# Attention in a language model tower: one power for both layer norms, the gather behind it, and the low-rank product ahead of the scores

## The chip, the cores and the metric

The kernel runs on one core of a Trainium2 chip. The metric is the device time in microseconds of one execution. The profile is of one execution; its engines are TensorE (PE, with its weight loads PEld), VectorE (DVE), ScalarE (ACT), GpSimd (POOL) and the queues that issue DMAs (SP and others).

## The reference

A tower of one block over 2 x 2048 token numbers, width 256, all in fp32:

```python
h = base_weight[x] + lora_A[x] @ lora_B * 2.0            # vocabulary 50257, rank 8
# attention on layernorm(h): linear attention with a causal state, 8 heads of 32
o = chunked_linear_attn(q, k, v)                         # (q k^T masked) v + q state
denom = max(|sum(q * cumsum(k))|, 1.0)
o = rmsnorm(o / denom, norm_w)                           # per head, eps 1e-5
h = h + o @ Wo.T
# MLP on layernorm(h): 256 -> 768 -> 256, weights quantised to 4 bits in blocks of 32,
# activations to 16 bits by one largest value over the whole tensor, sigmoid to 16 bits
h = h + ffn(layernorm(h))
```

Two things of it matter here. The two layer norms need (variance + 1e-5)^-0.5, one value per token. The division by denom and the head norm are one factor: o / denom / sqrt(mean(o^2) / denom^2 + eps) is o * (mean(o^2) + eps * denom^2)^-0.5, eight values per token. The kernel has denom as a 33rd column of each head's output.

## The kernel before, in words

The 4096 tokens are 32 tiles of 128 tokens, which take turns from the two sequences. The first half of the program is the attention part, the second the MLP, in which every activation is quantised by a largest value over all tokens, so that the two halves meet at one point. The change touches the attention part alone.

The attention part is a software pipeline written by hand. Each engine has a function iteration(g, u), for step i = 4g + u, in which work for several tiles stands: in step i, tile i+2 has its low-rank rows turned, tile i+1 is embedded and normed, tile i is projected to q, k and v, tile i-1 has its scores, tile i-2 its output and state, tile i-3 its head norm, output projection and second layer norm's sums, tile i-4 the second norm's product. run_pipeline (line 378) runs steps -2 to 7 as straight code, 8 to 23 as a loop of four steps, and 24 to 36 as straight code. Engines run their own instructions in order; between them semaphores stand (tile_wait, line 363). So an instruction that waits holds up all behind it on its engine.

**GpSimd** (line 594) does per step: the index copy for the next base gather (L600), the power of the first layer norm for tile i+1 (L608, x^-0.5 of one element per token), the state add of tile i-2 (L616, 264 elements), the power of the head norm (L620, eight elements), the power of the second layer norm for tile i-3 (L631, one element), one gather of low-rank rows (gather_lora, L580) and one gather of base rows (gather, L567), each for a tile four or more steps ahead. One step in four also copies four indices (L576).

**VectorE** (line 1166) does per step: o times its head norm (L1173), h = base row + low-rank product (L1181), bn_stats of h (norm_sums, L1132), the second norm's product of tile i-4 (normed, L1147), bn_aggr and variance + eps of tile i+1 (norm_stats, L1139 and L1141), the low part of o (low_part, L1153), half of the masked scores (L1205), the first norm's product (L1147 again), the other half of the masked scores (L1205), then a piece of the preparation of the MLP's weights (L1085 or L1093) or, in one step of four, the split of the low-rank rows (L970 to L978), the head norm's three small instructions (L1235 denominators, L1237 sums of squares, L1240 their sum), the low part of the normed x (L1153), h2 (L1253), its bn_stats (L1132), the largest value of the second normed rows (L1262), bn_aggr and variance + eps of tile i-3.

Because two-part f16 arithmetic stands in for fp32, every normed tile is split: TensorE transposes it (L1649 for x, L1640 for the second norm, L1595 for o), ScalarE copies the high part as f16 (helper at L672), and VectorE subtracts to get the low part (L1153). The projections use both (L1493 and L1494 the high part, L1497 the low part; L1512 to L1516 for q; L1665 for the output).

**TensorE** per step: projections of k and v (L1493 to L1497), q (L1512 to L1516), four score products (L1534, scores(0)), the low-rank product (L1561, lora_term), the other four score products (L1534, scores(1)), transposes of k (L1572), of the low-rank rows (L1583) and of o (L1595), the output (L1605, and L1620 with the masked scores), the new state (L1613), transposes L1640 and L1649, and the output projection (L1665).

## Time and profile before

| what | us |
| --- | --- |
| runs, device time | 607.77, 616.49, 617.31; median 616.49 |
| the profiled execution, device time | 607.71 |
| its span, from the first to the last instruction | 606.0 |
| attention part with what leads to it | up to about 320 |
| MLP part | about 320 to 606 |
| TensorE busy | 547.4 (90% of the span) |
| VectorE busy | 446.1 (74%) |
| ScalarE busy | 346.6 (57%) |
| GpSimd busy | 222.9 (37%) |

The granted TensorE clock is at its upper level (2.4 GHz) in the attention loop and behind it, and below it in the first 70 us. A duration in the trace is from an instruction's start to its end; instructions of one engine overlap a little, so the distance of two starts is often shorter than the first one's duration. An idle time is named by what ended it. GpSimd's spans are rough, and its distances of starts are the safer figures.

### The profile page before, as it was taken

How to read it: one execution, taken by the hardware profiler on the slowest of the kernel's cores; microseconds unless marked ns; L12 is line 12 of the kernel's file. 1: busy time of each engine (PE TensorE's matmuls, PEld its weight loads, DVE VectorE, ACT ScalarE, POOL GpSimd, SP SyncE). 2: the span in 40 equal slices, each digit the busy share in tenths (PEclk: the TensorE clock that was granted, in tenths of full speed). 3: DMA queues.
4: the chain of work that ended last, by engine and by line, in shares of the span. 5: the costliest groups of instructions: out<-in, count | busy, mean ns of one | idle time of the engine just before them, and what ended most of it. 6: DMA issues, size and time to landing. Idle time of an engine off the chain costs nothing.

```text
span 606.0 us, 11781 instructions
## 1 busy us (share of the span) xinstructions
PE 547.4 (90%) x3943; PEld 353.9 (58%) x3943; DVE 446.1 (74%) x908; ACT 346.6 (57%) x586; POOL 222.9 (37%) x286
## 2 busy tenths in 40 slices
PE   3588789999999999999878999998998999979997
PEld 2255567767777767777753444443333444448886
DVE  6556888888888888888763555579999899945542
ACT  1332345444454545455444555599997777769870
POOL 6523557766667666554420000034554000000000
PEclk8667999999999999999999999999999999999999
DMA  3500001111111011110000000000000000022533
GB/s 96 182 11 11 28 27 37 30 34 35 27 35 35 27 35 36 28 36 19 18 28 2 0 0 0 0 0 1 1 0 1 0 1 0 0 69 76 168 125 119
DMA packets 18993, 20.86 MB, mean 34 GB/s; under 512 B 2704, under 2 KB 17680, under 8 KB 18960
## 3 DMA queue, kind: packets, MB, share of 16 engines
q1 hardware_dynamic: 16160, 16.01, 8.1%
q0 software_dynamic: 2560, 4.33, 2.9%
q8 instruction: 18, 0.29, 0.2%
q14 instruction: 15, 0.12, 0.1%
q10 hardware_dynamic: 240, 0.10, 0.1%
HBM read 12.04 MB, written 8.39 MB: 34 GB/s over the span
## 4 chain that ended last, share of the span: by engine, by line
PE 39%; POOL 22%; issue 20%; DVE 15%; ACT 3%; POOLq 0%; DVEq 0%; DMA 0%; ACTq 0%
POOL onorm L620 5%; POOL big L580 4%; PE scores_ps L1688 3%; PE scores_ps L1693 3%; PE side_ps L1688 3%; PE side_ps L1693 3%; PE scores_ps L1689 3%; PE side_ps L1689 3%; POOL big L666 3%; POOL rstd L608 2%; DVE big L1205 2%; PE side_ps L1620 2%; POOL big L567 2%; PE side_ps L1777 2%; PE side_ps L1776 2%
## 5 line engine op out<-in xcount | busy, mean ns | idle before, releaser
L672 ACT ACTIVATE big<-side_ps 32x66 f32<-32x66 f32 (+4 forms) x265 | 81.7, 320 | 90.1 <-PE side_ps L1572 31.5
L672 ACT ACTIVATE quant<-big,scales 128x1536 int16<-128x1536 f32 (+3 forms) x52 | 75.6, 1464 | 13.2 <-DVE scales L955 13.2
L620 POOL TENSOR_TENSOR onorm<-meansq,minus_half 128x8 f32<-128x8 f32 x32 | 53.0, 1656 | 61.2 <-DVE meansq L1240 61.2
L672 ACT ACTIVATE big<-side_ps,scales 128x256 f32<-128x256 f32 x96 | 38.8, 472 | 61.1 <-PE side_ps L1497 59.8
L1620 PE MATMUL side_ps<-big 128*128 128x33 f32 x512 | 59.8, 272 | 0.0
L1620 PEld LDWEIGHTS side_ps<-big 128*128 128x128 f32 x512 | 59.7, 192 | 0.0
L1320 DVE TENSOR_REDUCE absmax<-big 128x1 f32<-128x1536 f32 (+1 forms) x32 | 55.9, 1749 | 2.5 <-DVE big L1380 1.6
L1147 DVE TENSOR_SCALAR big<-big,meanvar,rstd 128x256 f32<-128x256 f32 (+1 forms) x64 | 35.4, 553 | 12.7 <-POOL rstd L608 11.5
L1205 DVE TENSOR_TENSOR big<-scores_ps,xregion 128x512 f32<-128x512 f32 x64 | 43.4, 680 | 0.0
L1688 PE MATMUL scores_ps<-xregion,up_hi 128*128 (+1 forms) x96 | 36.5, 380 | 3.6 <-DVE up_absmax L1327 2.3
L1688 PE MATMUL side_ps<-xregion,up_hi 128*128 (+1 forms) x96 | 36.5, 380 | 2.8 <-DVE up_absmax L1327 2.8
L659 POOL TENSOR_SCALAR gate_hi<-quant 128x512 f32<-128x512 int16 x15 | 9.3, 617 | 79.9 <-ACT quant L672 77.6
L672 ACT ACTIVATE xregion<-quant 128x1536 f16<-128x1536 int16 (+3 forms) x27 | 32.8, 1214 | 7.7 <-PE side_ps L1782 3.9
L1689 PE MATMUL scores_ps<-xregion,up_lo 128*128 (+1 forms) x96 | 36.4, 379 | 0.0
L1689 PE MATMUL side_ps<-xregion,up_lo 128*128 (+1 forms) x96 | 36.4, 379 | 0.0
L1153 DVE SCALAR_TENSOR_TENSOR big<-side_ps,big 128x256 f16<-128x256 f32 x64 | 27.0, 423 | 11.5 <-ACT big L672 10.1
L580 POOL DMA_INDIRECT big<-in_L_tok_lora_A,lora_slot x32 | 33.0, 1031 | 6.8 <-issue 5.7
L567 POOL DMA_INDIRECT big<-in_L_tok_base_weight,idx_slot x32 | 30.7, 961 | 9.1 <-issue 8.8
L1534 PE MATMUL scores_ps<-big 32*128 32x128 f32 x512 | 33.6, 335 | 0.0
L1395 DVE TENSOR_TENSOR xregion<-quant,xregion 128x1536 f16<-128x1536 int16 x16 | 15.3, 957 | 24.0 <-ACT xregion L672 24.0
L1132 DVE BATCH_NORM_STATS2 stats<-big 128x6 f32<-128x256 f32 (+1 forms) x64 | 27.4, 427 | 7.0 <-DVE big L1181 0.5
L1497 PE MATMUL side_ps<-xregion,big 128*128 128x512 f16 x64 | 21.1, 413 | 9.9 <-DVE big L1153 9.7
(191 smaller groups left out, 1396.6 us busy)
## 6 DMA issues: line engine op xcount, KB each, us to landing
h_kept<-big SPq DMA_DIRECT2D x32, 128.0 KB, 1.7
xregion<-h_kept SPq DMA_DIRECT2D x8, 512.0 KB, 4.4
out_h<-xregion SPq DMA_DIRECT2D x16, 256.0 KB, 2.3
xregion<-in_L_ffn_w_up SPq DMA_DIRECT2D x1, 768.0 KB, 4.9
xregion<-in_L_ffn_w_gate SPq DMA_DIRECT2D x1, 768.0 KB, 6.7
xregion<-in_L_ffn_w_down SPq DMA_DIRECT2D x1, 768.0 KB, 8.6
big<-in_L_tok_lora_A,lora_slot POOLq DMA_INDIRECT x32, 2.4
big<-in_L_tok_base_weight,idx_slot POOLq DMA_INDIRECT x32, 2.7
```

The source lines that it names most:

```text
L567: pool.indirect_dma_start(base_ring[:, n], None, base, bass.IndirectOffsetOnAxis(ap=idx_slot[:, n:n + 1], axis=0)).then_inc(gathered[n], 16)
L580: pool.indirect_dma_start(lora_ring[:, u], None, lora_a, bass.IndirectOffsetOnAxis(ap=lora_slot[:, u:u + 1], axis=0)).then_inc(lora_gather ...
L620: pool.tensor_tensor(onorm[:, c % 2], meansq[:, c % 2], minus_half[:], ALU.pow).then_inc(onorm_ready, 1)
L672: return act.activation(dst, src, ACT.Copy, scale=scale)
L1147: dve.tensor_scalar(dst[:, c % 2:c % 2 + 1], h_all[:, at(g * GT + c, 1), :], meanvar[:, c % 2, which, 0:1], rstd[:, c % 2, which:which + 1 ...
L1205: dve.tensor_tensor(probs[:, (u - 1) % 2, r].rearrange("p r n t -> p r (n t)"), scores_ps[:, r, 0:NG * P], causal.rearrange("p (r n) -> p ...
L1320: dve.tensor_reduce(absmax[:, at(q * SLOTS + c, 1)], half_of(big, q, c), AX.X, ALU.max, apply_absolute_value=True).then_inc(done, 1)
L1534: last = pe.matmul(scores_ps[:, r, n * P:(n + 1) * P], qkt_ring[rows, (u - 1) % GT, NG + n], qkt_ring[rows, (u - 1) % GT, n], start=True, ...
L1620: last = pe.matmul(lo_bank[:, h * DV:(h + 1) * DV], probs[:, c % 2, h % HG, h // HG], v_ring[:, c % GT, h], start=False, stop=(h == H - 1) ...
L1688: pe.matmul(bank, hi[:, k, cols], xh[:, k, xs], start=(k == 0), stop=False)
L1689: pe.matmul(bank, lo[:, k, cols], xh[:, k, xs], start=False, stop=False)
L1693: last = pe.matmul(bank, hi[:, k, cols], xl[:, k, xs], start=False, stop=(k == KD - 1))
```

## The change

The same values are computed, but for roundings.

- One power for both layer norms. The variances of tile i+1 (first norm) and of tile i-4 (second norm) lie side by side in meanvar (meanvar_of), one VectorE instruction adds eps to both (norm_variances), and one GpSimd power of two elements gives both factors. norms_due says at the ends of the pipeline which of the two there is. The second norm's product, on VectorE, now stands right behind the first's.
- GpSimd's base gather stands right behind that power, ahead of the state add and the head norm's power; the low-rank gather stays behind the head norm's power. The state add waits in addition for xn_ready of tile i+1, the first norm's product.
- The head norm's denominators are clipped in place, in the 33rd column of the squares, and scaled by eps * 32; one row sum over all 33 columns then gives 32 times the old value. The factor 32^0.5 goes into the scale by which o is turned to f16 (O_TO_F16). The product L1240 and three small buffers are gone.
- TensorE's low-rank product (lora_term) stands ahead of scores(0), and not between scores(0) and scores(1).

```diff
--- before.py
+++ after.py
@@ -64,6 +64,7 @@
     GROUPS = TILES // GT
     GF = MF * GW
     HALF = GF // 2
+    O_TO_F16 = NORMED_TO_F16 * DH**0.5
     OT = D // P
     FILL = 2 * GT
@@ -368,6 +364,18 @@
             elif GT * g + c >= 0:
                 eng.wait_ge(s, min(GT * g + c + 1, TILES) * per)
+        def norms_due(g, u):
+            return slice(0 if due(g, u + 1) else 1, 2 if due(g, u - 4) else 1)
+        def norms_wait(eng, s, g, u):
+            eng.wait_ge(s, g * GT + (u + 2))
+        def meanvar_of(c, which):
+            return meanvar[:, (c + which) % 2, which]
         def slot_wait(eng, s, g, c, per):
             eng.wait_ge(s, g * per + (c // GT + 1) * per)
@@ -598,38 +606,33 @@
                     hold_on_constant(pool)
                     tile_wait(pool, h_ready, g, u)
                     pool.tensor_copy(idx_slot[:, u:u + 1], idx_by_slot[:, u, at(g + 1, 1)]).then_inc(slot_ready, 1)
-                c = u + 1
-                if due(g, c):
-                    tile_wait(pool, vareps_ready, g, c)
+                norms = norms_due(g, u)
+                if norms.start < norms.stop:
+                    norms_wait(pool, vareps_ready, g, u)
                     if fetch:
                         tile_wait(pool, slot_ready, g, u + GT)
-                    pool.tensor_tensor(rstd[:, c % 2, 0:1], vareps[:, c % 2, 0:1], minus_half[:, 0:1],
-                                       ALU.pow).then_inc(rstd_ready, 1)
+                    pool.tensor_tensor(rstd[:, (u + 1) % 2, norms], vareps[:, (u + 1) % 2, norms],
+                                       minus_half[:, norms], ALU.pow).then_inc(rstd_ready, 1)
+                if fetch:
+                    gather(u)
+                next_rows = u == 1 and due(g, 0) and due(g, 2 * GT)
                 c = u - 2
                 if due(g, c):
                     tile_wait(pool, state_kept, g, c)
+                    tile_wait(pool, xn_ready, g, u + 1)
                     pool.tensor_tensor(state[:, c % B], state[:, c % B], state_new[:, c % 2], ALU.add
                                        ).then_inc(state_ready, 1)
-                    tile_wait(pool, meansq_ready, g, c)
-                    pool.tensor_tensor(onorm[:, c % 2], meansq[:, c % 2], minus_half[:], ALU.pow
-                                       ).then_inc(onorm_ready, 1)
-                next_rows = u == 1 and due(g, 0) and due(g, 2 * GT)
                 if next_rows:
                     lora_slots(g + 2)
-                c = u - 3
-                if due(g, c):
-                    tile_wait(pool, vareps2_ready, g, c)
+                if due(g, c):
+                    tile_wait(pool, sumsq_ready, g, c)
                     if next_rows:
                         pool.wait_ge(lora_slots_ready, g + 3)
-                    pool.tensor_tensor(rstd[:, c % 2, 1:2], vareps[:, c % 2, 1:2], minus_half[:, 0:1],
-                                       ALU.pow).then_inc(rstd2_ready, 1)
+                    pool.tensor_tensor(onorm[:, c % 2], sumsq[:, c % 2], minus_half[:], ALU.pow
+                                       ).then_inc(onorm_ready, 1)
                 if fixed(g) and GT * g + u == -1:
                     gather(2)
                     gather(3)
@@ -642,8 +645,6 @@
                     gather_lora([u - 1])
                 elif u == 0 and due(g, -GT) and due(g, GT):
                     gather_lora([3])
-                if fetch:
-                    gather(u)
             run_pipeline(pool, iteration)
@@ -715,7 +716,7 @@
                 if due(g, c):
                     tile_wait(act, o_turned, g, c)
-                    copy(o_t[:, c % 2, 0], two_blocks(turn_bank), NORMED_TO_F16).then_inc(o_hi_ready, 1)
+                    copy(o_t[:, c % 2, 0], two_blocks(turn_bank), O_TO_F16).then_inc(o_hi_ready, 1)
                 c = u + 2
                 if due(g, c):
@@ -1132,26 +1133,35 @@
                 dve.bn_stats(stats6[:, which], h_all[:, at(g * GT + c, 1), :].rearrange("p o d -> p (o d)")
                              ).then_inc(done, 1)
-            def norm_stats(g, c, which, sums, first, second):
+            def norm_stats(g, c, which, sums, done):
                 hold_on_constant(dve)
                 tile_wait(dve, sums, g, c)
-                dve.bn_aggr(meanvar[:, c % 2, which], stats6[:, which]).then_inc(first, 1)
-                tile_wait(dve, first, g, c)
-                dve.tensor_scalar(vareps[:, c % 2, which:which + 1], meanvar[:, c % 2, which, 1:2], NORM_EPS,
-                                  None, ALU.add).then_inc(second, 1)
-            def normed(g, c, which, dst, ready, done):
-                tile_wait(dve, ready, g, c)
+                dve.bn_aggr(meanvar_of(c, which), stats6[:, which]).then_inc(done, 1)
+            def norm_variances(g, u):
+                norms = norms_due(g, u)
+                if norms.start < norms.stop:
+                    if norms.start == 0:
+                        tile_wait(dve, meanvar_done, g, u + 1)
+                    if norms.stop == 2:
+                        tile_wait(dve, meanvar2_done, g, u - 4)
+                    dve.tensor_scalar(vareps[:, (u + 1) % 2, norms], meanvar[:, (u + 1) % 2, norms, 1], NORM_EPS,
+                                      None, ALU.add).then_inc(vareps_ready, 1)
+            def normed(g, u, which, dst, done):
+                c = u - 4 if which else u + 1
+                norms_wait(dve, rstd_ready, g, u)
                 dve.tensor_scalar(dst[:, c % 2:c % 2 + 1], h_all[:, at(g * GT + c, 1), :],
-                                  meanvar[:, c % 2, which, 0:1], rstd[:, c % 2, which:which + 1],
+                                  meanvar_of(c, which)[:, 0:1], rstd[:, (u + 1) % 2, which:which + 1],
                                   ALU.subtract, ALU.mult).then_inc(done, 1)
-            def low_part(parts, c, ready):
+            def low_part(parts, c, scale, ready):
                 dve.scalar_tensor_tensor(out=parts[:, c % 2, 1], in0=turn_bank[:, 0:KD * P].rearrange(
-                    "p (k n) -> p k n", k=KD), scalar=NORMED_TO_F16, in1=parts[:, c % 2, 0],
+                    "p (k n) -> p k n", k=KD), scalar=scale, in1=parts[:, c % 2, 0],
                     op0=ALU.mult, op1=ALU.subtract).then_inc(ready, 1)
             o_bank = lo_bank[:, 0:H * DV].rearrange("p (h d) -> p h d", h=H)
@@ -1212,7 +1220,9 @@
                     mask_scores(0)
                 c = u + 1
                 if due(g, c):
-                    normed(g, c, 0, xn, rstd_ready, xn_ready)
+                    normed(g, u, 0, xn, xn_ready)
+                if due(g, u - 4):
+                    normed(g, u, 1, xn2, xn2_ready)
                 if i == -1:
                     low_attn_weights((0, 3))
                 c = u - 1
@@ -1232,20 +1242,18 @@
                     tile_wait(dve, squares_ready, g, c)
-                    dve.tensor_scalar(denom2[:].unsqueeze(2), squares[:, c % 2, :, DH:DV], 1.0, NORM_EPS,
-                                      ALU.max, ALU.mult).then_inc(denom2_done, 1)
-                    dve.tensor_reduce(ssq[:], squares[:, c % 2, :, 0:DH], AX.X, ALU.add).then_inc(ssq_done, 1)
-                    tile_wait(dve, ssq_done, g, c)
-                    tile_wait(dve, denom2_done, g, c)
-                    dve.scalar_tensor_tensor(out=meansq[:, c % 2], in0=ssq[:], scalar=1.0 / DH, in1=denom2[:],
-                                             op0=ALU.mult, op1=ALU.add).then_inc(meansq_ready, 1)
+                    one_more = squares[:, c % 2, :, DH:DV]
+                    dve.tensor_scalar(one_more, one_more, 1.0, NORM_EPS * DH, ALU.max, ALU.mult
+                                      ).then_inc(squares_clipped, 1)
+                    tile_wait(dve, squares_clipped, g, c)
+                    dve.tensor_reduce(sumsq[:, c % 2], squares[:, c % 2], AX.X, ALU.add).then_inc(sumsq_ready, 1)
                 c = u + 1
                 if due(g, c):
                     tile_wait(dve, xn_hi_ready, g, c)
                     tile_wait(dve, xn2_t_ready, g, u - 4)
-                    low_part(xn_t, c, xn_lo_ready)
+                    low_part(xn_t, c, NORMED_TO_F16, xn_lo_ready)
                 c = u - 3
                 if due(g, c):
@@ -1517,6 +1525,26 @@
                                              stop=(k == KD - 1), skip_group_check=True)
                     last.then_inc(q_done, 1)
+                def free_turn_bank():
+                    tile_wait(pe, xn_lo_ready, g, u)
+                    if fixed(g):
+                        tile_wait(pe, xn2_t_ready, g, u - 5)
+                        tile_wait(pe, lora_t_ready, g, u + 1)
+                        tile_wait(pe, o_lo_ready, g, u - 4)
+                def lora_term():
+                    c = u + 1
+                    if due(g, c):
+                        free_turn_bank()
+                        if fixed(g):
+                            tile_wait(pe, h_ready, g, u)
+                        pe.matmul(lora_out, lora_t[0:96, c % 2], lora_b_stack[0:96, :], start=True, stop=True
+                                  ).then_inc(lora_done, 1)
+                lora_term()
                 if i == 3:
                     turn_maxima(3, spare_scores)
                 if i == 4:
@@ -1542,26 +1570,6 @@
                     scores(1)
-                def free_turn_bank():
-                    tile_wait(pe, xn_lo_ready, g, u)
-                    if fixed(g):
-                        tile_wait(pe, xn2_t_ready, g, u - 5)
-                        tile_wait(pe, lora_t_ready, g, u + 1)
-                        tile_wait(pe, o_lo_ready, g, u - 4)
-                def lora_term():
-                    c = u + 1
-                    if due(g, c):
-                        free_turn_bank()
-                        if fixed(g):
-                            tile_wait(pe, h_ready, g, u)
-                        pe.matmul(lora_out, lora_t[0:96, c % 2], lora_b_stack[0:96, :], start=True, stop=True
-                                  ).then_inc(lora_done, 1)
-                lora_term()
                 if due(g, u - 1) and i != TILES:
                     scores(1)
                 c = u
```

The order of GpSimd's instructions in the straight steps, one step of before (L631 second norm's power, L580 low-rank gather, L567 base gather, L600 index copy, L608 first norm's power, L616 state add, L620 head norm's power):

```order
L600 COPY idx_slot<-idx 128x1 [waits h_ready,consts_ready]
L608 TENSOR_TENSOR rstd<-vareps,minus_half 128x1 [waits slot_ready,vareps_ready]
L616 TENSOR_TENSOR big<-big 128x264 [waits state_kept]
L620 TENSOR_TENSOR onorm<-meansq,minus_half 128x8 [waits meansq_ready]
L631 TENSOR_TENSOR rstd<-vareps,minus_half 128x1 [waits vareps2_ready]
L580 DMA big<-in_L_tok_lora_A,lora_slot 128x8
L567 DMA big<-in_L_tok_base_weight,idx_slot 128x256
```

and the same step of the changed kernel, where the lines are L608, L615, L575, L625, L634 and L588:

```order
L608 COPY idx_slot<-idx 128x1 [waits h_ready,consts_ready]
L615 TENSOR_TENSOR rstd<-vareps,minus_half 128x2 [waits slot_ready,vareps_ready]
L575 DMA big<-in_L_tok_base_weight,idx_slot 128x256
L625 TENSOR_TENSOR big<-big 128x264 [waits xn_ready,state_kept]
L634 TENSOR_TENSOR onorm<-sumsq,minus_half 128x8 [waits sumsq_ready]
L588 DMA big<-in_L_tok_lora_A,lora_slot 128x8
```

Six instructions stand where seven stood; between the head norm's power and the next layer norm's power there are the low-rank gather and the index copy, and no longer a power and two gathers.

VectorE in the second step of the loop, before, from h (L1181) to the second half of the masked scores (L1205):

```order
L1181 TENSOR_TENSOR big<-big,side_ps 128x256
L1132 BN_STATS stats<-big 128x6 [waits h_ready,consts_ready]
L1147 TENSOR_SCALAR big<-big,meanvar,rstd 128x256 [waits rstd2_ready]
L1139 BN_AGGR meanvar<-stats 128x2 [waits stats_done,consts_ready]
L1141 TENSOR_SCALAR vareps<-meanvar 128x1 [waits meanvar_done]
L367 REGISTER_ALU [waits o_hi_ready]
L1153 SCALAR_TENSOR_TENSOR big<-side_ps,big 128x256 [waits lora_t_ready]
L1205 TENSOR_TENSOR big<-scores_ps,xregion 128x512 [waits scores_done]
L1147 TENSOR_SCALAR big<-big,meanvar,rstd 128x256 [waits rstd_ready]
L1205 TENSOR_TENSOR big<-scores_ps,xregion 128x512
```

and now (L1157 is the norms' product, L1150 the sum with eps, L1213 the masked scores):

```order
L1191 TENSOR_TENSOR big<-big,side_ps 128x256
L1133 BN_STATS stats<-big 128x6 [waits h_ready,consts_ready]
L1140 BN_AGGR meanvar<-stats 128x2 [waits stats_done,consts_ready]
L1150 TENSOR_SCALAR vareps<-meanvar 128x2 [waits meanvar2_done,meanvar_done]
L363 REGISTER_ALU [waits o_hi_ready]
L1163 SCALAR_TENSOR_TENSOR big<-side_ps,big 128x256 [waits lora_t_ready]
L1213 TENSOR_TENSOR big<-scores_ps,xregion 128x512 [waits scores_done]
L1157 TENSOR_SCALAR big<-big,meanvar,rstd 128x256 [waits rstd_ready] x2
L1213 TENSOR_TENSOR big<-scores_ps,xregion 128x512
```

The second norm's product has moved from between bn_stats and bn_aggr to behind the first norm's product.

## Rows read from the trace of the kernel before

**Rows 1.** Busy time of each engine in a stretch of the loop.

```profile
core 0: us, PE busy (x) PEld busy (x) DVE busy (x) ACT busy (x) POOL busy (x), PEclk, DMA share, GB/s
146.00:180.00 34.00, 32.64 (x302) 24.26 (x301) 28.33 (x85) 16.59 (x53) 23.28 (x30) 1.00 0.11 33
```

**Rows 2.** The chain that ended last, from 170 to 215 us, by line.

```profile
by line: issue 47.2%; POOL onorm L620 14.9%; POOL big L580 9.9%; POOL rstd L608 7.6%; POOL big L616 6.4%; DVE big L1205 3.0%; POOL idx_slot L600 2.7%; POOL rstd L631 1.9%; POOL big L567 1.8%; DVE ssq L1237 1.5%; DVE xregion L1085 1.0%; DVE 
```

**Rows 3.** Timeline of GpSimd in the loop: start, us, engine, line, what, idle before.

```profile
187.74 0.73 POOL L616 TENSOR_TENSOR big<-big 128x264 f32<-128x264 f32 x1
...
190.37 1.66 POOL L620 TENSOR_TENSOR onorm<-meansq,minus_half 128x8 f32<-128x8 f32 x1 [1.90 <-DVE meansq L1240]
...
192.93 1.04 POOL L580 DMA_INDIRECT big<-in_L_tok_lora_A,lora_slot  x1 [0.17 <-issue]
...
194.28 0.94 POOL L567 DMA_INDIRECT big<-in_L_tok_base_weight,idx_slot  x1 [0.31 <-issue]
...
195.51 0.57 POOL L608 TENSOR_TENSOR rstd<-vareps,minus_half 128x1 f32<-128x1 f32 x1
...
198.50 1.66 POOL L620 TENSOR_TENSOR onorm<-meansq,minus_half 128x8 f32<-128x8 f32 x1 [1.71 <-DVE meansq L1240]
```

**Rows 4.** Waits, 120 to 280 us: who waited for whom, us, times, longest.

```profile
DVE big L1181 <- PE side_ps L1561: 4.8, 15, 0.3
```

**Rows 5.** Timeline of GpSimd, the first layer norm's power in five tiles.

```profile
87.69 0.57 POOL L608 TENSOR_TENSOR rstd<-vareps,minus_half 128x1 f32<-128x1 f32 x1
...
103.82 0.57 POOL L608 TENSOR_TENSOR rstd<-vareps,minus_half 128x1 f32<-128x1 f32 x1
...
236.98 0.57 POOL L608 TENSOR_TENSOR rstd<-vareps,minus_half 128x1 f32<-128x1 f32 x1
...
253.49 0.57 POOL L608 TENSOR_TENSOR rstd<-vareps,minus_half 128x1 f32<-128x1 f32 x1 [0.24 <-DVE vareps L1141]
...
284.49 0.54 POOL L608 TENSOR_TENSOR rstd<-vareps,minus_half 128x1 f32<-128x1 f32 x1 [1.65 <-DVE vareps L1141]
```

**Rows 6.** Timeline of one straight-line tile behind the loop, TensorE and VectorE.

```profile
265.31 0.59 PE L1497 MATMUL side_ps<-xregion,big 128*128 128x512 f16 x2
...
267.90 0.23 PE L1583 MATMUL side_ps<-ident_bf,big 128*96 128x128 bf16 x1
...
268.23 0.41 PE L1595 MATMUL side_ps<-ident,big 128*128 128x128 f32 x2
...
269.33 0.42 DVE L1153 SCALAR_TENSOR_TENSOR big<-side_ps,big 128x256 f16<-128x256 f32 x1 [0.45 <-ACT big L672]
...
272.52 0.42 DVE L1153 SCALAR_TENSOR_TENSOR big<-side_ps,big 128x256 f16<-128x256 f32 x1
...
273.08 0.59 PE L1497 MATMUL side_ps<-xregion,big 128*128 128x512 f16 x2
```

**Rows 7.** Timeline of a loop tile, TensorE and VectorE.

```profile
187.79 0.84 DVE L1147 TENSOR_SCALAR big<-big,meanvar,rstd 128x256 f32 x1 [0.62 <-POOL rstd L608]
...
193.40 0.25 PE L1583 MATMUL side_ps<-ident_bf,big 128*96 128x128 bf16 x1
...
193.53 0.41 PE L1595 MATMUL side_ps<-ident,big 128*128 128x128 f32 x2
...
193.70 0.40 DVE L1147 TENSOR_SCALAR big<-big,meanvar,rstd 128x256 f32 x1
...
194.22 0.15 DVE L1141 TENSOR_SCALAR vareps<-meanvar 128x1 f32<-128x1 f32 x1
...
194.55 0.42 DVE L1153 SCALAR_TENSOR_TENSOR big<-side_ps,big 128x256 f16<-128x256 f32 x1 [0.18 <-ACT big L672]
```

**Rows 8.** Groups by form, 102 to 238 us: xcount, busy us, mean ns, idle before.

```profile
L620 POOL TENSOR_TENSOR onorm<-meansq,minus_half 128x8 f32<-128x8 f32 x16 | 26.5, 1655 | 30.0 <-DVE meansq L1240 30.0
...
L608 POOL TENSOR_TENSOR rstd<-vareps,minus_half 128x1 f32<-128x1 f32 x17 | 9.6, 566 | 1.5
...
L1093 DVE TENSOR_SCALAR xregion<-xregion x8 | 2.8, 346 | 0.0
```

**Rows 9.** Line L1085, the weight pieces: ns least, median, most, starts, forms.

```profile
L1085 DVE TENSOR_TENSOR xregion<-xregion,big x15: 543/681/1752, 58.7 to 294.1; 128x512 f32<-128x512 f32 x9, - x4, 128x1536 f32<-128x1536 f32 x2
```

20 lines of the change are left out of this document (7 added, 13 removed).

## The prediction, made before the changed kernel had run

> **What bounds the kernel now.** I read the busy time by stretches first, then the chain of waits in the attention loop, then GpSimd's own row of instructions, then the starts of one instruction from tile to tile, and last single tiles. In a stretch of the loop TensorE is busy 32.6 of 34 us, VectorE 28.3 and GpSimd 23.3 [rows 1]. By that alone GpSimd would be left aside, and nothing has much room. The lines that change run in the attention part only, which ends at 320 us; the 286 us of the MLP behind it stay.
>
> The chain says which engine sets a tile: nearly half of it is "issue" and short gaps, and the four largest shares behind that are all GpSimd's [rows 2]. GpSimd's row shows why [rows 3]. From the start of one head norms' power (L620) to the next it takes 198.50 - 190.37 = 8.13 us. The first 5.7 of it are its own queue: 1.66 for that power, the second layer norm's power (L631), a low-rank gather (1.04, at 192.93), a base gather (0.94, at 194.28), the index copy, and the first layer norm's power (0.57, to 196.08). The variance that this last one needs had ended at 194.37 (L1141, 194.22 + 0.15) [rows 7]: it waited 1.14 us for the queue. Only behind it come VectorE's product, mask, weight piece and sums.
>
> The starts of L608 give the price of a tile [rows 5]: loop tiles (236.98 - 103.82) / 16 = 8.32 us; the two ahead of them (103.82 - 87.69) / 2 = 8.07; the two behind (253.49 - 236.98) / 2 = 8.26; and the next four (284.49 - 253.49) / 4 = 7.75. These last have no low-rank gather any more. So GpSimd shorter by 1.04 and a gap gives 7.75 and no less: there the next limit stands. It is TensorE: L1497 to L1497 is 273.08 - 265.31 = 7.77 [rows 6].
>
> **What the change does to GpSimd.** Per tile one power of one element goes (L631; of that length L608 has 0.565 [rows 8], and 0.2 of gap with it), the other gets a second element. Nobody ran a two-element power; the bounds are the row with one (0.565) and the row with eight (1.655) [rows 8]. A straight line through both gives 0.16 per element, so 0.72; I take that. Between vareps and the power nothing is left in GpSimd's queue but the index copy, since the base gather (0.94 and a gap of 0.3) goes behind the power. From the start of L620: 1.66, gap and low-rank gather to 2.8, copy to 3.1, then the power. Before it started at 5.14. The head norm's power is therefore no longer followed by a late first norm; the variance decides.
>
> **What it does to VectorE.** The vareps of both norms are one instruction (0.15 less), the head norm's product goes (0.17 less, with its wait), but the row sum now waits for the clip in place, some 0.15 that was overlapped. In all 0.1 to 0.2 less; I take 0.15 ahead of the norms and nothing at the sums. The clip is over 8 of 33 columns in place, and the sum over 33 instead of 32: 3% of 0.41, nothing. The factor that moves into the f16 scale costs nothing. The second norm's product moves from between bn_stats and bn_aggr to behind the first norm's product, so it no longer fills VectorE while that waits for other engines, and lies on the path to the mask and the sums: 0.33 of engine time (0.40 for one, less the overlap with the next). The first norm's product is 0.84 beside the state add (187.79), the second's 0.40 without it (193.70) [rows 7]; the new wait of the state add on xn_ready gives 0.44 back.
>
> **What it does to TensorE.** The order moves, the work does not. With the low-rank product ahead of the first four score products, h can start some 0.4 earlier (four of the eight score products go behind it), and VectorE waited 4.8 us in 15 of 19 tiles for the product [rows 4]. h is then held by the head norm's multiply in front of it, so some 0.3 of this counts. It starts variance and power earlier, which have slack already; it frees TensorE's L1583 by under 0.1.
>
> **The next bound, tile by tile.** TensorE: 7.77 in the straight-line tile, in which L1595 stands 268.23 - 267.90 = 0.33 behind L1583; in the loop it is 193.53 - 193.40 = 0.13 [rows 6, 7]. So 7.57, less the 0.07 for h: 7.5. VectorE's path through TensorE: L1595 to the low part of o 194.55 - 193.53 = 1.02 [rows 7]; that low part to the one of the next x 272.52 - 269.33 = 3.19 (with a weight piece of 0.68, the median of L1085 [rows 9]); the added product 0.33; to L1497 0.56 at most [rows 6], 0.5 taken; and L1497 to L1595 2.92 - 0.2 = 2.7. Sum 7.75. The four loop tiles differ by their weight piece: with 0.54, the least of L1085, it is 7.6, two with 0.35 (L1093 [rows 8, 9]) fall under TensorE's 7.5, the one that parts the low-rank rows takes about 7.85. Mean 7.6; for handovers that are now tight I take 7.65. The straight-line tiles have 1.10 instead of 1.02 and an L1595 at 2.85: 7.9.
>
> **Sum**, against the profiled execution's 607.7 us (span 606.0): loop 16 x (8.32 - 7.65) = 10.7. The two tiles ahead of it, 16.1 - 2 x 7.75 = 0.6. The two behind, 16.5 - 2 x 7.9 = 0.7. The next four, 31.0 - 4 x 7.9 = -0.6: they lose, since GpSimd did not bound them and the second product is now in their path. The filling tiles up to 87 us carry long weight pieces on VectorE: each gains at most what a loop tile gains, 6 x 0.7 = 4, at least nothing; I take 2.5. In the drain, with no scores to hide behind, the second norm's transposes now wait for a product behind the low part: -0.3. Together 13.6. So 594.1 us by the profiled execution. The runs shown lie at 607.8, 616.5 and 617.3, the profiled one at the lower level, and no view of the trace says why two are 9 us longer. Taken from the median the forecast is 602.9. As either level came twice in four executions, I name the middle, 598, and keep both in the range.
>
> **The port, row and rule.** L1147 began 0.05 behind the state add and ended 0.16 behind its end (187.79 + 0.84 against 187.74 + 0.73); the product at 193.70, with a gather beside it and no add, took 0.40 [rows 3, 7]. The Trainium skill (SBUF — State Buffer, on the shared port pair) says that VectorE in a two-port mode and GpSimd take that pair as an exclusive lock, and that whoever starts first keeps it for the whole instruction. By that rule the trace agrees, and the second norm's product, begun some 0.1 ahead of the released add, would be spared; were the add first, it would be 0.44 late. The rule speaks against this change in one more place: the same page says that a gather issued by GpSimd can stand still while VectorE holds the pair.
>
> **Rivals.**
> 1. The collision only moves. The state add is released by xn_ready, just as the second product runs on the same engine. If it gets in first, that product takes 0.84, TensorE's L1640 (ahead of L1649 in its queue) waits for it, and mask, piece and sums are 0.44 late: tiles of 8.05. Loop 16 x 0.27 = 4.3, the rest together 1: 602.4 by the profiled level, 606.8 in the middle. For it: the full price stands in the row of 187.79 [rows 7]. Against: VectorE issues the product right behind the first, GpSimd needs a semaphore's way, and has the base gather to end first.
> 2. VectorE's path hides. If the second product and the 0.7 us pieces overlap better than I add them, all tiles run at TensorE's 7.5 (7.7 straight): loop 13.1, ahead 0.7, behind 1.3, filling 4: 19, so 588.7 and 593 in the middle. For it: VectorE is idle 5.7 of 34 us [rows 1]. Against: that idle time lies ahead of the low part of o, where it cannot be used.
> 3. Slower: the base gather now stands in front of the state add and of the head norm's power, beside VectorE's busiest stretch. If it advances only while VectorE is idle, its 0.94 grows by the mask, two products, second mask and piece (0.6 + 0.35 + 0.35 + 0.6 + 0.5 = 2.4), the add ends about 1.3 late and the power starts that much late: tiles of 8.9, loop +9.3, other tiles +4: 621 at the profiled level, 625 in the middle. It decides from a gather of 2.2 us on, the slack that GpSimd has there. Against: the low-rank gather of 192.93 took 1.04 with a norm product of 0.40 beside it [rows 3, 7].
>
> **Chances.** Forecast 0.5, rival 1 0.23, rival 2 0.2, rival 3 0.07. The range is 589 to 609: its lower end is rival 2 at the lower level, its upper one rival 1 a little past the middle. What a measurement can tell from no change is about 2%, 12 us. My 13.6 lies just over it, so of the forecast's half two thirds fall on faster, with nearly all of rival 2 and a little of rival 1: 0.56. Within 2%: 0.38. Slower by over 2% is most of rival 3: 0.06.
>
> **What would show it.** Right, if: the first norm's power starts within 0.1 us of the merged vareps in loop tiles and takes about 0.72; both norm products take 0.40; loop tiles are 7.5 to 7.85 long and differ by their weight piece; TensorE's loads wait for the low part of x in the tile that parts the low-rank rows and hardly elsewhere; the four late tiles are no shorter than before. Wrong, if: the second product takes over 0.8 (rival 1); every loop tile is 7.5 (rival 2); the base gather takes over 2 us or L634 waits for GpSimd's own queue and not for the sums (rival 3); the filling tiles change by more than 4 us; or the MLP behind 320 us moves at all.

## The result, and the profile after

| | before | after |
| --- | --- | --- |
| runs of both on one chip, median us (lowest to highest) | 612.13 (606.94 to 617.31), 4 runs | 583.68 (583.42 to 585.06), 4 runs |
| profiled execution, span | 607.71, 606.0 | 583.49, 581.4 |
| stretch from the first norm's power in step 0 to step 6 | 62.3 | 53.6 |
| loop, per tile | 8.32 | 7.46 |
| MLP, from the last head norms' power to the end | 296.2 | 296.1 |

The changed kernel takes 0.9615 of the time before, with an interval of 0.9587 to 0.9643: faster, and by more than I had forecast. Two of the four runs of the kernel before, 616.5 and 617.3, were in a slower state, and the ratio leaves them out. 598 was named and 583.7 measured, below the range's 589. On the level of the profiled execution it is 24.2 us less (607.71 - 583.49), where I had 13.6.

The page of the changed kernel:

```profile
PE 528.3 (91%) x3943; PEld 348.2 (60%) x3943; DVE 436.0 (75%) x849; ACT 346.7 (60%) x586; POOL 217.3 (37%) x259
```

The shares look as before. The difference stands in a stretch of the loop, as [rows 1] had it (PE 32.64 of 34 us), and then in the filling stretch, which gained most for its length:

```profile
core 0: us, PE busy (x) PEld busy (x) DVE busy (x) ACT busy (x) POOL busy (x), PEclk, DMA share, GB/s
140.00:174.00 34.00, 33.72 (x330) 26.55 (x329) 30.32 (x85) 17.97 (x59) 24.58 (x29) 1.00 0.12 35
25.73:79.32 53.59, 41.53 (x373) 30.29 (x374) 40.54 (x102) 19.48 (x61) 27.75 (x33) 0.90 0.08 24
```

TensorE is now idle for 0.28 of 34 us. The same stretch of filling tiles before:

```profile
25.40:87.69 62.29, 50.00 (x385) 35.56 (x386) 43.22 (x112) 20.59 (x65) 27.06 (x36) 0.81 0.07 19
```

Idle TensorE is 12.3 us before and 12.1 after; nearly all of the 8.7 us is TensorE busy for less time, at a granted clock of 0.90 in place of 0.81.

The chain of waits from 170 to 215 us, by line, against [rows 2], where GpSimd's powers and gathers led:

```profile
by line: PE side_ps L1628 19.7%; PE scores_ps L1562 8.8%; PE side_ps L1673 7.3%; PE side_ps L1505 6.9%; PE side_ps L1613 5.0%; PE side_ps L1621 5.0%; PE side_ps L1580 5.0%; PE side_ps L1502 4.8%; PE side_ps L1501 4.8%; PE side_ps L1603 3.7%
```

No line of GpSimd is left among these ten. A loop tile by the timeline (start, us, engine, line, what, idle before), answering to [rows 3] and [rows 7]; L615 is the shared power, L1157 both norm products, L1094 a weight piece, L1524 the last of q's products, L1544 the low-rank product, L1562 the scores, L1580 the transpose of k:

```profile
180.31 1.67 POOL L634 TENSOR_TENSOR onorm<-sumsq,minus_half 128x8 f32<-128x8 f32 x1 [0.85 <-DVE sumsq L1249]
...
181.70 0.22 PE L1524 MATMUL side_ps<-big,xregion 128*128 128x128 f16 x1
...
181.76 0.27 PE L1544 MATMUL side_ps<-xregion,big 96*128 96x256 bf16 x1
...
181.96 0.73 PE L1562 MATMUL scores_ps<-big 32*128 32x128 f32 x16
...
182.62 0.44 PE L1580 MATMUL side_ps<-ident,big 128*128 128x128 f32 x2
...
184.16 0.72 POOL L615 TENSOR_TENSOR rstd<-vareps,minus_half 128x2 f32<-128x2 f32 x1 [0.77 <-DVE vareps L1150]
...
185.07 1.03 POOL L575 DMA_INDIRECT big<-in_L_tok_base_weight,idx_slot  x1 [0.20 <-issue]
185.22 0.73 DVE L1157 TENSOR_SCALAR big<-big,meanvar,rstd 128x256 f32 x2
...
186.13 0.76 POOL L625 TENSOR_TENSOR big<-big 128x264 f32<-128x264 f32 x1
...
186.47 0.66 DVE L1094 TENSOR_SCALAR xregion<-xregion  x1
```

Three readings. GpSimd waits again: the shared power stands 3.85 us behind the head norms' (184.16 - 180.31, before 5.14), and what it waited 0.77 for is the variance, not its own queue. The two products take 0.73 together beside a gather of 1.03, so neither is hit by the state add. But the add now runs beside the weight piece: by form L1094 takes 663 ns, where [rows 8] has 346. The other piece (L1086) takes 869 ns for 544 before, and in the tile that parts the low-rank rows a copy (L971) takes 516 for 194, so every loop tile still pays some 0.32 for the add.

Where the time went, by the starts of the first norm's power as in [rows 5]:

```profile
25.73 0.56 POOL L615 TENSOR_TENSOR rstd<-vareps,minus_half 128x1 f32<-128x1 f32 x1 [0.24 <-DVE vareps L1150]
...
79.32 0.73 POOL L615 TENSOR_TENSOR rstd<-vareps,minus_half 128x2 f32<-128x2 f32 x1 [0.45 <-DVE vareps L1150]
...
94.41 0.72 POOL L615 TENSOR_TENSOR rstd<-vareps,minus_half 128x2 f32<-128x2 f32 x1 [0.93 <-DVE vareps L1150]
...
213.77 0.72 POOL L615 TENSOR_TENSOR rstd<-vareps,minus_half 128x2 f32<-128x2 f32 x1 [0.48 <-DVE vareps L1150]
...
229.87 0.70 POOL L615 TENSOR_TENSOR rstd<-vareps,minus_half 128x2 f32<-128x2 f32 x1 [1.74 <-DVE vareps L1150]
...
260.26 0.71 POOL L615 TENSOR_TENSOR rstd<-vareps,minus_half 128x2 f32<-128x2 f32 x1 [1.89 <-DVE vareps L1150]
```

| stretch | after, us | gained | forecast |
| --- | --- | --- | --- |
| filling tiles, steps 0 to 6 | 53.59 | 8.7 | 2.5 |
| two ahead of the loop | 15.09, 7.55 each | 1.0 | 0.6 |
| 16 loop tiles | 119.36, 7.46 each | 13.8 | 10.7 |
| two behind | 16.10, 8.05 each | 0.4 | 0.7 |
| next four | 30.39, 7.60 each | 0.6 | -0.6 |
| from there to the end | 321.1 | 0.4 | -0.3 |

With 0.3 lost ahead of step 0 the sum is 24.6, the span's difference. Nine tenths of it (22.5) are in two rows, and those are the two to explain.

### The profile page after: what moved, and what is told of

It reads as the page before. It is cut to its first block, busy times and chain, and to the rows that moved or that the text cites. A ratio compares the mean times of both kernels' runs of the same rounds, so it can differ in the third digit from the quotient of the medians.

```text
span 581.4 us, 11714 instructions
## 1 busy us (share of the span) xinstructions
PE 528.3 (91%) x3943; PEld 348.2 (60%) x3943; DVE 436.0 (75%) x849; ACT 346.7 (60%) x586; POOL 217.3 (37%) x259
## 3 DMA queue, kind: packets, MB, share of 16 engines
HBM read 12.04 MB, written 8.39 MB: 35 GB/s over the span
## 4 chain that ended last, share of the span: by engine, by line
PE 62%; DVE 16%; issue 10%; POOL 6%; ACT 4%; DVEq 0%; DMA 0%; POOLq 0%; ACTq 0%
PE side_ps L1628 6%; PE scores_ps L1562 3%; PE scores_ps L1696 3%; PE side_ps L1505 3%; PE scores_ps L1701 3%; PE side_ps L1696 3%; PE side_ps L1701 3%; PE side_ps L1697 3%; PE scores_ps L1697 3%; POOL big L667 3%; PE side_ps L1673 2%; PE side_ps L1580 2%; PE side_ps L1784 2%; PE side_ps L1785 2%; PE side_ps L1501 2%
## 5 line engine op out<-in xcount | busy, mean ns | idle before, releaser
L634 POOL TENSOR_TENSOR onorm<-sumsq,minus_half 128x8 f32<-128x8 f32 x32 | 53.3, 1667 | 36.5 <-DVE sumsq L1249 36.5
L1213 DVE TENSOR_TENSOR big<-scores_ps,xregion 128x512 f32<-128x512 f32 x64 | 43.6, 682 | 0.0
L615 POOL TENSOR_TENSOR rstd<-vareps,minus_half 128x2 f32<-128x2 f32 (+1 forms) x37 | 25.0, 675 | 44.9 <-DVE vareps L1150 44.9
L575 POOL DMA_INDIRECT big<-in_L_tok_base_weight,idx_slot x32 | 32.8, 1026 | 6.5 <-issue 6.2
L588 POOL DMA_INDIRECT big<-in_L_tok_lora_A,lora_slot x32 | 32.5, 1016 | 7.2 <-issue 6.1
L1286 DVE TENSOR_TENSOR xregion<-quant,xregion 128x1024 f16<-128x1024 int16 (+1 forms) x8 | 5.5, 692 | 32.4 <-ACT xregion L673 32.4
```

The source lines that it names most:

```text
L575: pool.indirect_dma_start(base_ring[:, n], None, base, bass.IndirectOffsetOnAxis(ap=idx_slot[:, n:n + 1], axis=0)).then_inc(gathered[n], 16)
L588: pool.indirect_dma_start(lora_ring[:, u], None, lora_a, bass.IndirectOffsetOnAxis(ap=lora_slot[:, u:u + 1], axis=0)).then_inc(lora_gather ...
L634: pool.tensor_tensor(onorm[:, c % 2], sumsq[:, c % 2], minus_half[:], ALU.pow).then_inc(onorm_ready, 1)
L1213: dve.tensor_tensor(probs[:, (u - 1) % 2, r].rearrange("p r n t -> p r (n t)"), scores_ps[:, r, 0:NG * P], causal.rearrange("p (r n) -> p ...
```

## The experiments

Times are medians, ratios are to the kernel before on the same chip, with a 95% interval. "Tile" is the mean distance of head norms' powers over 16 loop tiles (8.34 before, 7.50 after), "fill" the time to the head norms' power of step 8 (106.8 before, 98.0 after), both from the profiled execution. I call the parts P (TensorE's order), G (base gather behind the power) and M (the shared power with the sums and the state add's wait).

**P alone**, on the kernel before:

```
+                lora_term()
                 if i == 3:
                     turn_maxima(3, spare_scores)
...
                     scores(1)
...
-                lora_term()
                 if due(g, u - 1) and i != TILES:
                     scores(1)
```

> The kernel before with one part of the change: TensorE's low-rank product ahead of scores(0). Theory A (loop bound by GpSimd's queue, filling tiles by a serial chain): the loop keeps 8.32 us a tile, since the variance already waited for GpSimd; the filling tiles, where h is on the chain, get shorter by about 0.7 each at the lower clock: 3 to 4 us off in all, near 603. Theory B (h's product is hidden in both): within 1 us of before, 607.

604.62, ratio 0.9957 (0.9927 to 0.9988); tile 8.39, fill 101.9. In the loop it gives nothing, since GpSimd's queue sets the tile; but the filling tiles get 5.0 us shorter by this edit alone, and I had allowed them 4 for everything. What it takes away there is a wait of VectorE for the low-rank product (who waited for whom in steps 0 to 6: us, times, longest; before, with P alone, changed kernel):

```profile
DVE big L1181 <- PE side_ps L1561: 10.5, 5, 4.4
...
DVE big L1181 <- PE side_ps L1536: 4.8, 2, 2.7
...
DVE big L1191 <- PE side_ps L1544: 5.1, 3, 2.7
```

**G alone**:

```
+                if fetch:
+                    gather(u)
                 c = u - 2
...
                     gather_lora([3])
-                if fetch:
-                    gather(u)
```

> The kernel before with the base gather right behind the first norm's power (ahead of the state add and the head norm's power), nothing else. Theory A (GpSimd's queue bounds the loop): 1.2 us leave the chain from the head norm's power to the first norm's power, loop tiles fall from 8.32 to between 7.5 and 7.9, 16 x 0.6 = 10 us off and the two tiles on either side with them: 594 to 597. Theory B (what counted was the sum of the small edits): under 4 us off.

597.59, ratio 0.987 (0.9793 to 0.9946); tile 7.90, 16 x 0.44 = 7 us. No stall: the gather takes 1.03, and the product beside it its usual 0.41. But the state add now meets the weight piece, which takes 0.94 for 0.35, so this version exchanges one collision for another.

```profile
188.78 1.03 POOL L567 DMA_INDIRECT big<-in_L_tok_base_weight,idx_slot  x1 [0.19 <-issue]
188.97 0.41 DVE L1147 TENSOR_SCALAR big<-big,meanvar,rstd 128x256 f32 x1
...
189.84 0.76 POOL L618 TENSOR_TENSOR big<-big 128x264 f32<-128x264 f32 x1
...
189.90 0.94 DVE L1093 TENSOR_SCALAR xregion<-xregion  x1
```

**P and G** together on the kernel before:

> Both of these on the kernel before: low-rank product early and gather early. Theory A: the two add, since one serves the filling tiles and the other the loop: 590 to 593, leaving 7 to 9 us for the shared power, the product behind it and the clip. Theory B (moving the norm's product behind the first one and the single power carry the rest of the loop's gain): loop tiles stay above 7.7.

589.59, ratio 0.9713 (0.9694 to 0.9732); tile 7.57, fill 98.8. I had expected P to serve the filling tiles only. In the loop P, worth nothing alone, is worth 0.33 per tile behind G.

**M alone** (the changed kernel with both moves undone), and M with one move each:

> The changed kernel with both moves undone (base gather at the end of GpSimd's step, low-rank product between the two halves of the scores), so that the shared power, the second product behind the first, the new wait of the add and the clip in place are left. It completes the table of the three parts. Theory A (GpSimd's queue, shortened by one power and its gap, 0.75, and the late h behind it): loop tiles of 7.9 to 8.1, filling tiles up to 2 us shorter than before in all, 600 to 604. Rival (each part adds what it adds elsewhere, so that this part is the 6 us by which the full change beats both moves together): 601 with loop tiles of 8.25.

> The changed kernel with the low-rank product back between scores(0) and scores(1). Theory A (h is on the chain of the filling tiles and has slack of 0.5 us in the loop): filling tiles longer by 0.5 each, loop tiles by 0 to 0.1: 586 to 588. Rival (early h is what lets the loop run at TensorE's pace): loop tiles longer by 0.3, 590 or more.

> The changed kernel with the base gather back at the end of GpSimd's step, behind the low-rank gather. Theory A (one queue of GpSimd sets the loop): from the head norm's power to the first norm's power 1.67 + 0.18 + 1.02 + 0.3 + 0.95 + 0.3 = 4.4 us, where now 3.6 to 4.0 are there; the power is 0.5 to 0.8 late, against a slack on VectorE of some 0.3: tiles of 7.8 to 8.0, 589 to 592 in all. Rival (the gather was harmless once a power had gone): within 1 us of 583.5.

| parts | us | ratio (interval) | tile | fill |
| --- | --- | --- | --- | --- |
| M | 599.77 | 0.9846 (0.977 to 0.9922) | 7.77 | 104.0 |
| G + M | 602.53 | 0.9872 (0.9814 to 0.993) | 7.88 | 103.9 |
| P + M | 586.43 | 0.962 (0.9559 to 0.968) | 7.60 | 98.1 |
| P + G + M | 583.68 | 0.9615 (0.9587 to 0.9643) | 7.50 | 98.0 |

G and M do the same job: either takes GpSimd's queue off the path, and the second adds little: with P in place M gives 0.07 a tile more and G 0.10, and without P the tile of G and M together is 0.11 longer than that of M alone. My price for the late gather was too high (7.8 to 8.0 a tile, 7.60 measured), and for the late low-rank product too low (586 to 588, 602.5 measured). P is the large one once the queue is short: 597.59 - 589.59 = 8.0 us on top of G, 13.3 on top of M and 602.53 - 583.68 = 18.9 on top of both. Not all of that is time saved in the order itself. Of the 17.2 us between the spans of the last pair, 5.9 lie in the filling tiles, 6.1 in the loop, and 4.6 in the tiles behind it, where the granted clock is 0.86 without P (277 to 302 us) and 1.00 with it (263 to 286 us). P + G has such an end too, with 0.77 from 270 to 292 us: of the 5.9 us that M takes off it, 3.5 lie there.

The timeline shows what P saves in the loop. With P undone:

```profile
184.24 0.22 PE L1524 MATMUL side_ps<-big,xregion 128*128 128x128 f16 x1
...
184.38 0.50 PE L1561 MATMUL scores_ps<-big 32*128 32x128 f32 x8
...
184.82 0.28 PE L1544 MATMUL side_ps<-xregion,big 96*128 96x256 bf16 x1
...
185.03 0.50 PE L1561 MATMUL scores_ps<-big 32*128 32x128 f32 x8
...
185.47 0.44 PE L1580 MATMUL side_ps<-ident,big 128*128 128x128 f32 x2
```

From the last product of q to the transpose of k TensorE takes 185.47 - 184.24 = 1.23 us here and 182.62 - 181.70 = 0.92 in the changed kernel, and no wait for another engine stands in between. The sixteen score products take 0.66 in one run, where two runs of eight take 0.44 each; the rest is the step from the products of q onto the scores, 0.14, which is 0.06 onto the low-rank product. So P saves 0.31 us of TensorE's own time, the same in every loop tile, of the 0.38 by which the tile is shorter.

**The product behind all scores**, to part the two effects of P (unbroken scores, early h):

```
-                lora_term()
                 if i == 3:
...
                     scores(1)
+                lora_term()
```

> The changed kernel with the low-rank product behind all 16 score products: they stand together as in the change, but h comes 0.66 later than there and 0.2 later than with the product in the middle. Theory T (what the order saves is TensorE's own time, since the eight and eight score products overlap only when nothing stands between them): loop tiles 0.1 to 0.3 longer than 7.50, well under the 7.88 of the product in the middle, 586 to 594. Rival H (the early h is what counts): loop tiles 7.9 or more, 602 or more.

```profile
188.36 0.22 PE L1524 MATMUL side_ps<-big,xregion 128*128 128x128 f16 x1
...
188.51 0.73 PE L1561 MATMUL scores_ps<-big 32*128 32x128 f32 x16
...
189.17 0.28 PE L1544 MATMUL side_ps<-xregion,big 96*128 96x256 bf16 x1
...
189.29 0.38 PE L1580 MATMUL side_ps<-ident,big 128*128 128x128 f32 x2
189.67 0.42 DVE L1191 TENSOR_TENSOR big<-big,side_ps 128x256 f32 x1 [0.45 <-issue]
...
190.24 0.25 PE L1591 MATMUL side_ps<-ident_bf,big 128*96 128x128 bf16 x1 [0.57 <-DVE big L1191]
```

The median is 615.01, but the runs spread from 605.1 to 617.2 and gave no clear ratio; the tile is 8.12. The scores are unbroken (0.66), and the transpose of k comes 189.29 - 188.36 = 0.93 behind q, so theory T is right on what the order saves. But the tile is as rival H had it: the transpose of the low-rank rows (L1591) waits 0.57 for h, which takes the gain away. So an unbroken run of scores pays only with h early, and P gives both.

**Without the state add's new wait**:

```
-                    tile_wait(pool, xn_ready, g, u + 1)
```

> The changed kernel without the state add's wait for xn_ready. Theory A (the base gather, in front of the add, ends at the same time as the first product anyway): the add starts at most 0.1 earlier, one of the norm products is lengthened to 0.8 in some tiles, 0 to 3 us more: 583.5 to 586. Rival (the wait is what takes the collision away): a product of 0.84 in every loop tile, 16 to 30 x 0.4: 590 or more.

618.88, ratio 1.0108 (1.0022 to 1.0193): that one wait is worth 35 us, where I had expected 0 to 3. Tile 9.25.

```profile
190.29 0.90 ACT L672 ACTIVATE big<-side_ps 32x66 f32<-32x66 f32 x4 [0.36 <-PE side_ps L1620]
...
190.77 1.03 POOL L575 DMA_INDIRECT big<-in_L_tok_base_weight,idx_slot  x1 [0.20 <-issue]
...
191.22 1.52 DVE L1156 TENSOR_SCALAR big<-big,meanvar,rstd 128x256 f32 x1
...
191.83 0.75 POOL L624 TENSOR_TENSOR big<-big 128x264 f32<-128x264 f32 x1
...
192.80 0.44 PE L1647 MATMUL side_ps<-ident,big 128*128 128x128 f32 x2 [0.84 <-DVE big L1156]
...
193.38 1.49 PE L1672 MATMUL side_ps<-xregion,big 128*128 128x256 f16 x6
```

The second product takes up to 1.52 us, TensorE waits 0.84 for it, and the granted clock of the loop falls:

```profile
120.00:260.00 140.00, 127.42 (x1144) 98.44 (x1142) 113.74 (x288) 61.33 (x198) 82.31 (x95) 0.90 0.10 30
```

In the changed kernel this stretch has 1.00. Six products of L1672 take 1.49 in the tile above, where the same six (L1673 in the changed kernel) take 0.82 at the upper clock level. So in this version a wait on the engine that sets the time costs a second time, through the clock. It need not: with the product behind all scores TensorE waits 0.57 for h in a tile, and the granted clock from 120 to 260 us is 1.00 there.

**The same, with the gather last in the step**, to see whether the gather ahead of the add makes the price:

> The changed kernel without the add's wait for xn_ready, and with the base gather at the end of the step, so that nothing stands between the power and the add. It tells how the add blocks the second product. Theory L (the add shuts VectorE's product out from the moment its own waits are met, also while a gather still runs in front of it): now claim and start fall together at state_kept, the block ends 0.75 + 0.16 later, so the second product takes about 0.9 and not 1.5, loop tiles 8.0 to 8.3: 592 to 598. Rival (with the wait gone the collision costs the same wherever the gather stands): products of 1.4 to 1.5, tiles of 9 and more, 612 to 620.

```profile
187.38 0.73 POOL L622 TENSOR_TENSOR big<-big 128x264 f32<-128x264 f32 x1
...
187.42 0.84 DVE L1156 TENSOR_SCALAR big<-big,meanvar,rstd 128x256 f32 x1 [0.41 <-POOL rstd L615]
```

600.52, ratio 0.9858 (0.9774 to 0.9942); tile 8.25, which is theory L's, with a time 2.5 us past its range. One product is hit, the first, for 0.84 instead of 0.40: 0.44 more, rival 1's price, and in other tiles up to 0.56 more. With the gather ahead it is up to 1.12 more (1.52 - 0.40), at least twice as much.

**The state add behind the head norms' power**, without the wait:

```
                     pool.tensor_tensor(onorm[:, c % 2], sumsq[:, c % 2], minus_half[:], ALU.pow
                                        ).then_inc(onorm_ready, 1)
+                    tile_wait(pool, state_kept, g, c)
+                    pool.tensor_tensor(state[:, c % B], state[:, c % B], state_new[:, c % 2], ALU.add
+                                       ).then_inc(state_ready, 1)
```

> A version: the changed kernel with the state add moved behind the head norm's power, its wait for xn_ready dropped (the state is needed two steps later). There VectorE runs instructions that read PSUM and one tensor of SBUF. Theory A (what is left of the collisions are the weight pieces, 0.67 against 0.35 and 0.87 against 0.54 beside the add): pieces go back to 0.35 and 0.54, VectorE's path is 0.3 shorter in three of four tiles, loop tiles 7.3 to 7.4, 579 to 582. Rival (the add now delays the low-rank gather and through it the power by 0.75, more than its slack of 0.56 to 0.8 and VectorE's behind it): tiles of 7.5 to 7.7, 583 to 588.

581.17, ratio 0.9523 (0.9461 to 0.9585); tile 7.33, as expected, and the best of all versions, 2.5 us below the changed kernel. The weight pieces are back at their old length (by form, 102 to 214 us: xcount, busy us, mean ns, idle before):

```profile
L1154 DVE TENSOR_SCALAR big<-big,meanvar,rstd 128x256 f32 x30 | 11.1, 411 | 0.0
...
L1091 DVE TENSOR_SCALAR xregion<-xregion x7 | 2.4, 350 | 0.0
L1083 DVE TENSOR_TENSOR xregion<-xregion,big x4 | 2.2, 543 | 0.0
```

**Two powers of one element** in place of the shared one:

```
+                    for k in range(norms.start, norms.stop):
+                        pool.tensor_tensor(rstd[..., k:k + 1], vareps[..., k:k + 1], ..., ALU.pow
+                                           ).then_inc((rstd_ready, rstd2_ready)[k], 1)
```

> The changed kernel with two powers of one element each, first norm first, in the place of the one of two elements, same place in the queue. Theory A (GpSimd has slack in the loop, the shared power is worth nothing by itself): the first norm's factor comes 0.15 sooner, the second's 0.4 later, the gather and the add 0.4 later: within 1.5 us of 583.5. Rival (one power fewer is a part of the gain): 586 or more.

```profile
189.94 0.86 POOL L628 TENSOR_TENSOR big<-big 128x264 f32<-128x264 f32 x1
...
190.12 0.71 DVE L1252 TENSOR_SCALAR big<-big 128x8 f32<-128x8 f32 x1
```

589.61, ratio 0.9678 (0.9613 to 0.9744); tile 7.75, so the rival's time. The shared power, 0.72 instead of twice 0.57, is worth 0.25 a tile, 4 us in the loop, but not by its own length: the first product starts 1.06 behind the power in both. The rows show how: gather and add come 0.4 later, and the add (L628) meets the head norms' clip (L1252), which takes 0.71 for 0.16 (in the tile that parts the low-rank rows, 0.79 for 0.18 in L977). That is 0.55 more, where the weight piece beside the add lost 0.31 in the changed kernel, and the difference, 0.24, is the tile's.

**The three old small sums** (clip apart, sum over 32, weighted sum) in place of clip and one sum:

> The changed kernel with the head norm's three small instructions of before (denominators, sum of squares, their product and sum) in place of the clip in place and the one sum; the scale of o goes back with them. Theory A (the clip's wait takes what the third instruction had, VectorE's path from the clip to the low part of x was 0.55 to 0.60 in both): loop tiles within 0.05 of 7.50, 583 to 585. Rival (one instruction fewer on VectorE's path is 0.1 to 0.2 a tile): 587 to 590.

590.42, ratio 0.9715 (0.965 to 0.9779), the profiled execution 587.83. The time is the rival's, the tile of 7.55 is theory A's: 0.06 each, 0.9 us in the loop. Of the 4.7 us between the spans the loop has these 0.9, the last tiles 1.6 (one interval there is 8.75 for 7.63, and the granted clock from 265 to 288 us is 0.92), and 2.0 lie in the MLP, where nothing differs. So the sums are worth about nothing where I said so, and the rest of the difference has no cause that the edit shows.

**More TensorE work in the filling tiles**, to see whether the clock made the gain there. In steps 1 to 5 of the kernel before:

```
+                        for _ in range(12):
+                            pe.matmul(kv_bank[:, 0:D], zeros[:], wkv_t[:, 0, 0, 0:D], start=False, stop=False)
```

> The kernel before with 12 extra TensorE products of 256 columns by a matrix of zeros in each of the filling steps 1 to 5, where TensorE waits for the low part of x. They change nothing in the sums. Theory C (part of the filling tiles' gain is the granted clock: 0.81 in the 62 us of the filling tiles before, 0.90 in the 54 after): the clock in the first 88 us rises to about 0.9 and the time falls by 2 to 5 us, to 603 to 606. Rival (the clock there follows from the shorter chain and gives nothing back): the time stays at 607 or rises by the extra products, up to 5 us.

```profile
25.00:45.00 20.00, 15.00 (x114) 9.61 (x115) 9.81 (x24) 4.54 (x13) 5.37 (x11) 0.83 0.06 15
45.00:65.00 20.00, 18.29 (x174) 14.25 (x172) 15.84 (x39) 7.83 (x27) 10.79 (x14) 1.00 0.06 15
65.00:85.00 20.00, 16.49 (x144) 12.04 (x144) 16.65 (x50) 6.80 (x21) 10.39 (x14) 0.93 0.10 29
```

The kernel before has 0.66, 0.83 and 0.91 there. The clock rose as wanted, and the time did not fall: 611.87, ratio 1.0033 (0.9985 to 1.0082), as the rival had it. The three first intervals of head norms' powers went from 32.2 to 30.0, and two behind them, where the products stop, from 16.4 to 21.7; in them the clock of one tile gave way, as these two rows of its timeline show (start, us, engine, line, what):

```profile
74.74 1.87 PE L1625 MATMUL side_ps<-big 128*128 128x33 f32 x16
...
87.30 3.46 PE L1625 MATMUL side_ps<-big 128*128 128x33 f32 x16
```

So more work gained 2.2 us where it stood and lost 5.3 behind it, and VectorE still waits for the low-rank product (9.8 us in five tiles, 10.5 without the extra work). How much the clock gave the changed kernel's filling tiles this run does not tell, since the extra products take time of their own.

## Why the prediction was right in sign and too small

**GpSimd's queue: right.** The power waits for its variance (0.77 in the row) and starts 0.17 behind it, where I gave 0.1 and the kernel before had 1.14. It takes 0.72 as the straight line said, both products take 0.40 to 0.41, and the base gather 1.03. The table of parts confirms the reading from the other side: with TensorE's order alone the loop did not move (8.39), and G alone or M alone brought 0.44 and 0.57.

**TensorE's order: wrong, and the loop's error.** The step reads "The order moves, the work does not", and that it frees the transpose of the low-rank rows, L1583, which waits for h, "by under 0.1". Measured are 0.31 of TensorE's own time per tile, from sixteen scores in one run, and that transpose stands another 0.1 nearer to the one of k (median over the loop tiles 0.33, and 0.42 with P undone). My bound of 7.5 for TensorE is therefore too high: the pattern of four, by head norms' powers, is 7.23, 7.47, 7.80 and 7.44, and with the state add moved away the shortest is 6.94. 16 x (7.65 - 7.46) = 3.0 of the missing 11. The two rows of [rows 7] on which I built the floor, L1583 and L1595, do not show the scores at all. The trace of before had the scores and the product at 191.90 to 192.98, 1.08 us, with 0.43 for eight scores; that sixteen in one run take 0.66 no row of it could show, but an unknown of that kind belonged in the bounds, and I had set it to nothing.

The longest tile, 7.80, lies near the 7.85 of my path through VectorE partly by luck: that path had no collision in it, and the copy in this tile takes 0.32 longer beside the add. With the add moved away the same tile takes 7.68. I had also said that TensorE's loads wait for the low part of x in that tile and hardly elsewhere. They wait in all sixteen:

```profile
PEld side_ps L1505 <- DVE big L1163: 7.3, 16, 0.8
```

**The filling tiles: wrong, and the larger error.** I took 2.5 with a cap of 4, by "each gains at most what a loop tile gains". They gained 8.7, and single ones of them 0.6 to 2.1. No engine is full there, so there is no next bound after 0.7: each step is a chain through several engines, at a low granted clock. My [rows 4] had VectorE's wait for the low-rank product from 120 us on, 4.8 us in 15 tiles; in the filling tiles, which I did not ask for, it was 10.5 us in five, and P halves it. P alone brings 5.0, M alone 2.8, G alone 2.3, and P with either 8.0 to 8.7. TensorE's busy time fell from 50.0 to 41.5. By the granted clock as a factor the busy time is 50.0 x 0.81 = 40.5 and 41.5 x 0.90 = 37.4 at full clock: some 3 us less work and some 5 by the clock. That is an estimate from the two rows of that stretch, and no run parts the clock from the wait.

**Late tiles and drain: wrong sign, small.** I had -0.6 and -0.3 for a second product on the path, and measured +0.6 and +0.4. The product is on the path, but P counts there too. Four distances of head norms' powers behind the loop show both: 7.57 to 7.78 before, 7.25 to 7.37 with P alone, 7.27 to 7.46 with P and G, and 7.49 to 7.71 in the changed kernel, where the second product has moved onto the path.

**The median.** I named 598, the middle of two levels, 3.9 above the 594.1 by the profiled execution. The changed kernel's runs lie within 1.6 us, all near its profiled execution, so these 3.9 were given for nothing. No profile caught the kernel before at its upper level, and what makes that level stays open.

**Rivals.** Rival 1 did not come: the second product takes 0.41. The experiment without the wait shows that in this order only the wait on xn_ready holds it off, and that my price of 0.44, right without a gather ahead of the add, was less than half of the one with it (1.12). I had counted that gather as a safeguard, and it made the collision worse. The collision did move, though to a place that I had not named: the weight piece, 663 for 346 ns. Moving the add away gave 0.17 per tile back in the loop. Rival 2 (all loop tiles at TensorE's 7.5, 588.7 by the profiled level) was nearest, for a half-right reason: TensorE is busy 33.7 of 34 us, but its loads still wait for VectorE in every tile, the tiles differ by what VectorE does in them, and 7.5 was not its bound. Rival 3 is out: the gather took 1.03 in VectorE's busiest stretch.

## What to carry to other kernels

Empty the queue that binds before judging anything else: the same move on TensorE was worth nothing in the loop while GpSimd set the tile, and 0.33 to 0.38 a tile afterwards, so parts of a change tried one at a time on the old kernel would have ranked the largest last. When an order changes on an engine, read the distance from the first to the last instruction of the moved run, not single durations: small products in one unbroken run cost less than in two. A stretch in which no engine is full has no "next bound": ask for its waits by themselves, since those of the loop do not tell them. And where two engines collide, look in each version at which instruction is hit. The state add met the first norm's product in the kernel before, the weight piece with G alone and in the changed kernel, the clip with two powers, and with M alone or with P and M nothing of VectorE's grew beside it.
